# Transposing the probabilities of an attention item by a DMA from SBUF to SBUF

## The edit

SyncE issues, for every item, one transposing DMA from `ebuf` to `atbuf`, which gets a third buffer. TensorE's five transposes and ScalarE's copy go. The exponential of item i+2 waits for the DMA of item i, and so does the values product of item i. The unit is cut in two parts instead of three. On SyncE's queue, the sixteen stores to `x1scr` are issued behind the DMA of item 33, and fourteen loads of `ostage` behind that of item 112.

```diff
-        atbuf = [rx[:, 12160:12800], rx[:, 12800:13440]]
+        atbuf = [rx[:, 12160:12800], rx[:, 12800:13440], rx[:, 13440:14080]]
...
 def prog_sync(sy):
-            for f in range(16):
-                sy.wait_ge(v_bf, XMADE[f])
-                sy.dma_start(out=x1scr_d[:, f * 1024:(f + 1) * 1024], in_=xplace[XAT[f]]).then_inc(d_x1st, 16)
-            sy.wait_ge(d_x1st, 256)
-            for n in range(14):
-                if n == 2:
+            for i in range(NI):
+                sy.wait_ge(v_nrm, i + 1)
+                if i >= 3:
+                    sy.wait_ge(t_av, i - 2)
+                sy.dma_start_transpose(out=atbuf[i % 3].rearrange("p (c q) -> p c q", c=5),
+                                       in_=ebuf[i % 2]).then_inc(d_pt[i % 3], 16)
+                if i == 33:
+                    sy.wait_ge(v_bf, 64)
+                    for f in range(16):
+                        sy.dma_start(out=x1scr_d[:, f * 1024:(f + 1) * 1024],
+                                     in_=xplace[XAT[f]]).then_inc(d_x1st, 16)
+                if i == 112:
                     sy.wait_ge(t_un, NU)
-                t, c0 = n % 8, n // 8 * 1024
-                sy.dma_start(out=ostage[n], in_=xs_d[...]).then_inc(d_xs[n], 16)
+                    sy.wait_ge(d_x1st, 256)
+                    for n in range(14):
+                        t, c0 = n % 8, n // 8 * 1024
+                        sy.dma_start(out=ostage[n], in_=xs_d[...]).then_inc(d_xs[n], 16)
             sy.wait_ge(t_av, NI)
...
 def prog_tensor(t):
-            def turn(i):
-                ...
             def values(i):
-                t.wait_ge(a_pt, i + 1)
+                t.wait_ge(d_pt[i % 3], 16 * (i // 3 + 1))
...
                 scores(i)
-                unit(NU0 + k - 16, 0, 3)
+                unit(NU0 + k - 16, 0, 2)
                 values(i - 2)
-                unit(NU0 + k - 16, 1, 3)
-                turn(i - 1)
-                unit(NU0 + k - 16, 2, 3)
+                unit(NU0 + k - 16, 1, 2)
...
             out_lora(0, 0, 8)
             values(126)
-            turn(127)
             out_lora(0, 8, 16)
...
 def prog_scalar(s):
-                        s.wait_ge(t_pt, i - 1)
+                        s.wait_ge(d_pt[(i - 2) % 3], 16 * ((i - 2) // 3 + 1))
                         s.wait_ge(v_rc, i - 1)
                     s.activation(ebuf[i % 2], pS, AF.Exp, ...)
-                if i >= 1:
-                    turned(i - 1)
```

More of the change, by code:

```diff
@@ L231, in build_nc @@
         d_w = [sem("d_w0"), sem("d_w1"), sem("d_w2"), sem("d_w3")]
+        d_pt = [sem("d_pt0"), sem("d_pt1"), sem("d_pt2")]
         d_hx, d_lbo, d_x1st, d_x1a, d_x1b = (sem("d_hx"), sem("d_lbo"), sem("d_x1st"), sem("d_x1a"),
@@ L239, in build_nc @@
         t_tr, t_bc, t_un, t_fw = sem("t_tr"), sem("t_bc"), sem("t_un"), sem("t_fw")
-        t_sc, t_pt, t_av = sem("t_sc"), sem("t_pt"), sem("t_av")
+        t_sc, t_av = sem("t_sc"), sem("t_av")
         t_s1o, t_o, t_r, t_h, t_dj, t_dw = (sem("t_s1o"), sem("t_o"), sem("t_r"), sem("t_h"), sem("t_dj"),
@@ L255, in build_nc @@
                                                 sem("a_s1"), sem("a_rot"))
-        a_vev, a_fw, a_exp, a_pt, a_ao = (sem("a_vev"), sem("a_fw"), sem("a_exp"), sem("a_pt"),
-                                          sem("a_ao"))
+        a_vev, a_fw, a_exp, a_ao = sem("a_vev"), sem("a_fw"), sem("a_exp"), sem("a_ao")
         a_s1o, a_aff, a_g, a_zh = sem("a_s1o"), sem("a_aff"), sem("a_g"), sem("a_zh")
@@ L354, in build_nc @@
         pS = pL_t[:, 0:640]
-        pT = pM_t[:].bitcast(BF16)[:, 0:640]
         U, AFTER = _units()
@@ L439, in prog_sync @@
             sy.dma_start(out=masks_s, in_=masks_d).then_inc(d_mask, 16)
-            for f in range(16):
-                sy.wait_ge(v_bf, XMADE[f])
-                sy.dma_start(out=x1scr_d[:, f * 1024:(f + 1) * 1024], in_=xplace[XAT[f]]).then_inc(d_x1st, 16)
-            sy.wait_ge(d_x1st, 256)
-            for n in range(14):
-                if n == 2:
-                    sy.wait_ge(t_un, NU)
-                t, c0 = n % 8, n // 8 * 1024
-                sy.dma_start(out=ostage[n], in_=xs_d[512 + t * 128:640 + t * 128, c0:c0 + 1024]).then_inc(d_xs[n], 16)
+            for i in range(NI):
[10 more added lines that the diff above has]
+                if i == 112:
+                    sy.wait_ge(t_un, NU)
+                    sy.wait_ge(d_x1st, 256)
+                    for n in range(14):
+                        t, c0 = n % 8, n // 8 * 1024
+                        sy.dma_start(out=ostage[n], in_=xs_d[512 + t * 128:640 + t * 128, c0:c0 + 1024]
+                                     ).then_inc(d_xs[n], 16)
             sy.wait_ge(t_av, NI)
@@ L597, in scores @@
                          start=True, stop=True).then_inc(t_sc, 1)
-            def turn(i):
-                t.wait_ge(v_nrm, i + 1)
-                if i >= 1:
[L602 to L608, removed]
             def values(i):
@@ L620, in values @@
                     mm = t.matmul(bank(6 + j % 2, lo, lo + 128), v_buf(g, qt + c, hh * 128, 128),
-                                  atbuf[i % 2][:, c * 128:(c + 1) * 128], start=(c == 0), stop=(c == 4))
+                                  atbuf[i % 3][:, c * 128:(c + 1) * 128], start=(c == 0), stop=(c == 4))
                 mm.then_inc(t_av, 1)
@@ L699, in prog_tensor @@
                 if k < 128:
-                    unit(NU0 + k - 16, 0, 3)
+                    unit(NU0 + k - 16, 0, 2)
                 else:
-                    out_heads(k - 128, 0, 3)
+                    out_heads(k - 128, 0, 2)
                 if i >= 2:
@@ L705, in prog_tensor @@
                 if k < 128:
-                    unit(NU0 + k - 16, 1, 3)
+                    unit(NU0 + k - 16, 1, 2)
                 else:
-                    out_heads(k - 128, 1, 3)
-                if i >= 1:
-                    turn(i - 1)
-                if k < 128:
-                    unit(NU0 + k - 16, 2, 3)
-                else:
-                    out_heads(k - 128, 2, 3)
+                    out_heads(k - 128, 1, 2)
             t.wait_ge(a_ao, 31)
@@ L1016, in affine @@
                              scale=col(ONEP, t)).then_inc(a_aff, 1)
[L1018 to L1022, removed]
             def heads_out(j):
```

## The program it belongs to

```python
def _L0_attn_ref(x, ...):                     # 16 heads of 128, window of 512
    h = x * rsqrt(mean(x * x, -1) + EPS) * norm_w
    Q, K, V = (_lora_proj(h, w, A, B, 1 / 16) for each of q, k, v)   # then rope on Q and K
    valid = (j <= i) & (j >= i - WIN + 1)
    scores = einsum('bhqd,bhkd->bhqk', Q, K) / sqrt(DH)
    attn = softmax(scores + mask, axis=-1)
    out = einsum('bhqk,bhkd->bhqd', attn, V)
    return x + _lora_proj(out, wo, oA, oB, 1 / 16)

def _L0_ffn_ref(x, ...):                      # 2048 -> 8192 -> 2048
    x = fwht(x * SU_ug) / 64
    x = silu(x @ W_gate.T * sg) * (x @ W_up.T * su)
    x = fwht(x * SU_dp) / 64
    return x @ W_down.T * sd

xn = layernorm(x)
x = x + _L0_attn_ref(xn) + _L0_ffn_ref(xn)
```

## Where the time went without the edit

| | |
|---|---|
| time, median of 3 runs | 2255.42 us (2252.54 to 2400.53) |
| time of the profiled execution | 2252.64 us |
| its span on the slowest core (all cores) | 2251.1 us (2238.1 to 2251.1) |
| TensorE matmul busy | 2154.9 us, 96% |
| VectorE busy | 843.0 us, 37% |
| ScalarE busy | 573.6 us, 25% |
| the chain that ended last | 94% TensorE |
| first and last transpose of the items (L606) | start at 183.7 us and 778.0 us |
| SyncE's queue | 58.29 MB, 7.9% of the 16 DMA engines |
| GpSimd's queue | 134.95 MB, 32.5% |
| transposes (L606), 640 matmuls | 219 ns each in the profile |
| ScalarE's copy of them (L1022) x128 | 88.6 us busy, 692 ns each |

### One profiled run, no edit

One profiled execution on the slowest core, in us unless ns is written; L12 is line 12 of the kernel. 1 busy time (PEld: TensorE's weight loads), 2 busy tenths in 40 slices (PEclk: granted clock), 3 DMA queues, 4 the chain that ended last, 5 costly groups with the idle time before them and its releaser, 6 DMA issues.

```text
span 2251.1 us, 32357 instructions; the slowest of 8 cores (2238.1 to 2251.1 us)
## 1 busy us (share of the span) xinstructions
PE 2154.9 (96%) x11672; PEld 1066.2 (47%) x11672; DVE 843.0 (37%) x1619; ACT 573.6 (25%) x939; POOL 71.8 (3%) x139
## 2 busy tenths in 40 slices
PE   2879999999999999999999999999999799999999
PEld 1535566556656533444444444444444344444444
DVE  6647774554454421112141214431422493010101
ACT  2545555555556500111111111111111100000000
POOL 0000000000000000000000000000000000000000
PEclk9999999999999989999999999999999899999999
DMA  8332243222123666333333333333333533636461
GB/s 223 103 68 42 39 119 65 44 38 41 37 53 86 147 172 146 74 75 75 75 75 75 75 75 75 75 76 75 76 75 75 111 77 84 140 90 136 92 137 52
DMA packets 40599, 195.29 MB, mean 87 GB/s; under 512 B 4800, under 2 KB 5312, under 8 KB 23296
## 3 DMA queue, kind: packets, MB, share of 16 engines
q0 software_dynamic: 18992, 134.95, 32.5%
q1 hardware_dynamic: 21456, 58.29, 7.9%
HBM read 307.18 MB, written 20.97 MB: 146 GB/s over the span
## 4 chain that ended last, share of the span: by engine, by line
PE 94%; DVE 2%; ACT 1%; issue 1%; DMA 1%; SPq 0%; DVEq 0%; ACTq 0%
PE pU L765 20%; PE pL L765 13%; PE pU L577 12%; PE pU L562 7%; PE pM L765 6%; PE pU L785 6%; PE pU L637 4%; PE pN L785 4%; PE pL L785 4%; PE pM L785 2%; PE pU L796 2%; PE pL L595 2%; PE pN L620 2%; PE pM L606 2%; PE pN L796 1%
## 5 line engine op out<-in xcount | busy, mean ns | idle before, releaser
L765 PE MATMUL pU<-rx,rw 128*128 128x512 bf16 x2064 | 457.8, 380 | 4.1 <-DMA rx<-x1scr 4.1
L765 PEld LDWEIGHTS pU<-rx,rw 128*128 128x128 bf16 x2064 | 202.2, 98 | 249.2 <-issue 7.1
L577 PE MATMUL pU<-big,rw 128*128 128x512 bf16 x1280 | 311.7, 379 | 0.0
L765 PE MATMUL pL<-rx,rw 128*128 128x512 bf16 x1360 | 303.8, 379 | 0.0
L964 DVE SCALAR_TENSOR_TENSOR big<-pU,wscup_su,gring 128x512 bf16<-128x512 f32 x86 | 64.6, 751 | 443.0 <-ACT gring L1092 425.9
L765 PEld LDWEIGHTS pL<-rx,rw 128*128 128x128 bf16 x1360 | 133.1, 98 | 160.5
L562 PE MATMUL pU<-rw,big 128*128 128x256 bf16 x1536 | 199.1, 274 | 0.0
L903 DVE CUSTOM_DVE_ANT_0 pL<-pL,rx 128x640 f32<-128x640 f32 x128 | 106.5, 832 | 172.4 <-PE pL L596 172.4
L577 PEld LDWEIGHTS pU<-big,rw 128*128 128x128 bf16 x1280 | 116.2, 98 | 109.8 <-issue 1.4
L785 PE MATMUL pU<-rw,big 128*128 128x512 bf16 x552 | 150.2, 381 | 16.1 <-DVE big L954 16.1
L562 PEld LDWEIGHTS pU<-rw,big 128*128 128x128 bf16 x1536 | 141.5, 98 | 25.6 <-issue 0.6
(11 more groups left out here) (161 smaller groups left out, 1956.0 us busy)
## 6 DMA issues: line engine op xcount, KB each, us to landing
rw<-wupT POOLq DMA_DIRECT2D x32, 1024.0 KB, 8.9
rw<-wgT POOLq DMA_DIRECT2D x32, 1024.0 KB, 10.4
rw<-wdT POOLq DMA_DIRECT2D x32, 1024.0 KB, 8.8
big<-xs SPq DMA_DIRECT2D x8, 1024.0 KB, 5.9
rw<-wkT POOLq DMA_DIRECT2D x8, 1024.0 KB, 8.4
rw<-wvT POOLq DMA_DIRECT2D x8, 1024.0 KB, 8.4
rw<-wqT POOLq DMA_DIRECT2D x8, 1024.0 KB, 8.5
big<-xs SPq DMA_DIRECT2D x16, 512.0 KB, 20.2
```

Of the source, the lines that this page charges most:

```text
L577: t.matmul(bank(bk), wslot(s, f * 256 + a * 128, f * 256 + a * 128 + 128), h_tile(f, hc, 512), start=(f == 0), stop=False)
L765: mm = t.matmul(bank(r % 6), wslot(s, c0, c0 + 128), x1_tile(f, half * 512, 512), start=(f == 0), stop=(f == 15))
```

## On the chip

The edit cost 1.4% of the run time.

The profiled execution took 2282.66 us, with a span of 2280.8 us on its slowest core (2265.3 to 2280.8 us on all). The ratio to the kernel before is 1.0136, with a 95% interval of 1.0112 to 1.0161: 1.4% slower, some 30 us. The median of the five runs, 2449.56 us, contains runs in which one die was given a lower clock; the ratio and all that follows leave those out.

What follows compares the result with a forecast made beforehand. TensorE was taken to bound the kernel, without idle time over the items. From 2255 us, minus 36 for transposes, plus 33 for xs loads, 17 for stores and 43 beside weight loads: 2312 us, range 2240 to 2620.

Steps and rivals of the forecast that it cites:

- The saving, 36 us at most: On TensorE, taking away the five transposes, which hold it 0.28 us per item, saves 36 us at most, 1.6%.
- ScalarE's copy is worth nothing by itself: Removing ScalarE's copy, 0.69 us per item, gains nothing by itself, since that engine waits for others.
- The DMA has 7.0 us before TensorE waits: Per item, the transposing DMA has 7.0 us before TensorE waits; 160 KB may land in time on a free queue.
- Beside weight loads, 43 us: For the 43 items during the 24 loads of 1 MB, an estimated 1 us of waiting each, 43 us.
- The burst of loads of xs: At item 113, xs loads ahead on the same queue land near 40 us, so its transpose costs 33 us of waiting.
- The sixteen stores, 17 us: At item 34, stores of 4 MB ahead on the same queue need about 24 us, giving 17 us of waiting.
- The sum, 2312 us: Whole kernel: 2312 us, slower by 2.5%; chances 0.55 slower by over 2%, 0.42 within 2%, 0.03 faster by over 2%.
- The way to the other side, 2239 us: Transposes land within 7 us even beside weight loads and get past the bursts: 2255 - 36 + 20 = 2239 us.
- The slow tail: Were each transpose to hold its queue for 7 us, an item would take 7 us, the whole near 2550 us.

## Afterwards

### Why the prediction was right in its direction, and which terms were off

The main cause of the measured 1.4%: the transposing DMA lands too late for TensorE wherever other loads keep the DMA engines busy, above all in the last sixteen items, where fourteen loads of 512 KB are issued together. It lands in 2.6 us when the DMA engines are quiet, in up to 10.5 us when it is issued together with a 1 MB weight load, and in 17.9 us behind the burst of loads, while TensorE allows it about 7 us. The removed transposes save 36 us; TensorE's waits, and its matmuls at the lower clock behind them, cost 66 us. Up to the scores of item 112 the changed kernel was 6.1 us ahead (531.7 us instead of 537.8); from there to the last item's scores it took 93.8 us instead of 57.6. Runs show the cause: without the burst the items took 19.8 us less, with one item's time more for each transpose 26.0 us less, with both 49.6 us less, and the kernel, which then leaves the loads out, took 1.1% less time than the kernel before (ratio 0.9888, interval 0.9861 to 0.9914).

- *The saving, 36 us at most, because five transposes hold TensorE for 0.28 us per item.* Right. Where no load was in the way, an item took 4.42 us instead of 4.71.
- *ScalarE's copy is worth nothing by itself.* Nothing contradicts it, though no run tests it alone: no wait for ScalarE's copy was on TensorE's path before, and outside the burst of loads TensorE waits for ScalarE hardly longer after the change than before.
- *The DMA has 7.0 us before TensorE waits, and a transpose may land in time on a free queue.* Right. Between 380 and 712 us transposes landed in 2.6 to 7.7 us, and TensorE waited 1.1 us for them in all.
- *Beside weight loads, 43 us in 43 items at 1 us each.* The mechanism was right, its size and spread were wrong. Giving each transpose an item's time more won 26.0 us, 20.3 of them up to item 112, and not evenly: of 15.1 us of waits before 380 us, 13.2 fell on five items beside weight loads, and nearly none on the next 330 us, though weight loads run there too. There the transposes are issued 1 to 2 us before a load and land in 2.6 to 5.5 us, or about 3 us behind it and land in 5.4 to 7.7 us, mostly inside their 7 us. Early on VectorE's Hadamard pairs delay the normalisation, by 1.3 us in the item followed in the trace, and in four of the five items the transpose is issued within 0.5 us of the load and lands in 7.1 to 10.5 us. With the pairs made small the same four are issued 1.0 to 1.8 us before the load, land in 2.6 to 5.2 us, and the waits beside weight loads fell from 13.2 to 3.2 us.
- *The burst of loads of xs stands in front of item 113's transpose on the same queue, 33 us.* The burst was rightly seen as dear, but the term was too large: leaving the loads out won 19.8 us, and item 113's wait was 16.4 us, with 10.4 us more through ScalarE's scaling of the rows that these loads bring. That TensorE was idle for 33 of the 75 us from 715 to 790 is a coincidence: 5.6 us of it are a wait beside weight loads. The reason given, the order in the queue, was wrong: with the loads moved to GpSimd's queue the transposes were issued in at most 2.0 us and still landed after 12.5 to 27.9 us, and the kernel got no faster (ratio 1.0155). The loads keep the shared engines full (a DMA share of 1.04 from 720 to 740 us in that run), and the queue's order does not decide it. It did not matter that two loads were no longer early: put back early, they made no difference clear of noise (1.0131), and one wait became 24.2 us.
- *The sixteen stores, 17 us of waiting at item 34.* This step failed. Their rate was taken from the loads (at which 4 MB need 23 us, not the 24 written); but they landed in 3.1 us each, and item 34 waited 1.9 us: its probabilities were ready at 358.9 us, and SyncE, which was issuing the stores for about 10 us, issued their transpose at 364.4 us.
- *The sum, 2312 us, slower by 2.5%, and 0.55 on slower by over 2%.* Measured 1.4%, some 30 us instead of 57, so the outcome that was given most did not come. The stores were put too high by 15 us, the weight loads by 17 us and the burst by 13 us, 45 us in all; waits that are left even with more time and without the burst, and the clock, neither of them in the sum, took some 18 us back. That the time still fell inside the wide range, and came as near as it did, is in part luck: errors of both signs met.
- *The clock* was not in the sum. The granted clock was a mean of 0.55 of full speed in the second part of the wait of 16.4 us (740 to 750 us) and 0.59 in the 10 us behind, mostly the 1.2 GHz level, and seven matmuls took 3.19 us (at the 2.4 GHz level, a little later, 1.67 us). Behind the early wait of 4.2 us eight took 3.62 us instead of 1.89. Such waits are paid for again behind them.
- *The way to the other side, 2239 us, if transposes land within 7 us and get past the bursts.* This did not happen (and the 20 us that it adds for what is left have no working). A time like it came in another way: with one item more of time and without the burst the transposes still landed late, and the ratio was 0.9888. The slow tail, each transpose holding its queue for 7 us, did not come either: items in the quiet stretch followed every 4.42 us.

### What to carry to other kernels

Moving work from a full engine to the DMA engines trades a fixed cost for a latency that here depended on the other traffic (2.6 us in a quiet stretch, 17.9 us behind a burst): take the landing time beside the largest transfer that runs at the same time, not that on a quiet chip, and give the consumer that much time by buffers and program order. Another queue did not help here, where the DMA engines were full; leaving the burst out did, and so did one more stage of buffering. A wait removed inside the burst came back as the next wait, so price a burst by the time of its end. And look where in the kernel the loss falls before looking for its cause: here the first 112 of 128 items together were faster than before.

### What the runs showed of the hardware that was not expected

- A transposing DMA of 128x640 two-byte elements from SBUF to SBUF takes SyncE 1.2 us to issue and lands in 2.6 us in a quiet stretch. The 128 of them moved 79.28 - 58.29 = 21 MB more on SyncE's queue, in 107472 - 21456 = 86,016 more packets, 672 for each transpose.
- Issuing can block: with fourteen loads ahead on the same queue the issue of one transpose took 10.2 us, and that of one load up to 8.1 us.
- Sixteen stores of 256 KB from SBUF to DRAM, which land in 3.1 us each, took SyncE about 10 us to issue and so held back a transpose that could have been issued 5.5 us earlier; once issued it landed in 3.4 us. Behind fourteen loads of 512 KB it landed in 17.9 us instead of 2.6.
